# Routing weights spread by DMA and applied on GpSimd in a fused attention and mixture-of-experts block

### Which function is being tuned?

```python
x = x + tanh(g_xattn) * cross_attention(layernorm(x), ctx, mask)
xf = layernorm(x).reshape(-1, 128)
top_v, top_i = top_k(xf @ Wr + expert_bias, 2)
rw = zeros(T, 8).at[arange(T)[:, None], top_i].set(softmax(top_v))
h  = silu(einsum('td,edf->tef', xf, Wg)) * einsum('td,edf->tef', xf, Wu)
out = einsum('te,ted->td', rw, einsum('tef,efd->ted', h, Wd))
out = out + silu(xf @ Sg) * (xf @ Su) @ Sd
x = x + tanh(g_ffn) * out.reshape(x.shape)
```

### Which lines change?

The 0/1 matrix and the routing matmul go. VectorE no longer splits the weights into two parts; it writes them as fp32 into every twelfth column, TensorE transposes them to 96 rows, and VectorE copies these to SBUF. Eight DMAs per sequence copy each expert's row to 64 partitions, into buffers that the attention has finished with. GpSimd multiplies SiLU's output with them, and VectorE only by the up product. VectorE's hidden product moves from the front of a step to behind most of its other work; the late pieces of the third and fourth sequence get earlier steps, and GpSimd adds the output bias to all four inputs ahead of its loop.

```diff
-    "project": [15, 24, 34, 47], "residual": [15, 25, 35, 47], "ln2": [17, 27, 36, 48], "t2": [18, 28, 39, 49],
-    "x2h": [17, 27, 38, 49], "x2l": [18, 28, 39, 49], "logits": [19, 29, 41, 50], "sum": [19, 30, 41, 49], "first_pick": [20, 31, 44, 49], "pick": [22, 32, 45, 50],
-    "weights": [24, 34, 46, 52], "rt": [27, 35, 48, 54],
+    "project": [15, 24, 34, 44], "residual": [15, 25, 35, 44], "ln2": [17, 27, 36, 45], "t2": [18, 28, 39, 46],
+    "x2h": [17, 27, 38, 46], "x2l": [18, 28, 39, 46], "logits": [19, 29, 41, 47], "sum": [19, 30, 41, 47], "first_pick": [20, 31, 42, 48], "pick": [22, 32, 43, 48],
+    "weights": [24, 34, 44, 49], "rt": [27, 35, 45, 50],
...
+            def send_weights(b):
...
+                sp.wait_ge(drained, DRAIN[("rt", b)] + 1)
+                for e in range(E):
+                    half = slice(FE * (e % 2), FE * (e % 2 + 1))
+                    sp.dma_start(RWB[b][half, e // 2], RWT[RWC * e:RWC * e + 1, b % 2].unsqueeze(1).to_broadcast([1, FE, S])).then_inc(d_rw[b], 16)
...
+            def routed(n):
+                b, c = ffn_chunk(n)
+                if c == FC - 1:
+                    return
...
+                pool.wait_ge(silu_ready, n + 1)
+                if c == 0:
+                    pool.wait_ge(d_rw[b], 16 * E)
+                if n >= 2:
+                    pool.wait_ge(drained, DRAIN[("up", n - 2)] + 1)
+                pool.tensor_tensor(AR[:, n % 2], SL[:, n % 2], RWB[b][:, c], ALU.mult).then_inc(ar_ready, 1)
...
                 for b in due("residual", now):
                     pool.wait_ge(var2_ready, b + 1)
                     rstd(MV2, VE2, RS2, b, rs2_ready)
...
                     pool.tensor_tensor(EX[:, b], EULER[:], DM[:, b], ALU.pow).then_inc(ex_ready, 1)
+                if now >= CHUNKS:
+                    routed(now - CHUNKS)
...
-                step(v.tensor_tensor(RW[:, b], RA[:, b], RB[:, b], ALU.add))
-                step(v.tensor_copy(RHL[:, b, :, 0], RW[:, b]))
-                v.tensor_tensor(RHL[:, b, :, 1], RW[:, b], RHL[:, b, :, 0].bitcast(F32), ALU.subtract).then_inc(rhl_ready, 1)
...
+                v.tensor_tensor(RWX[:, b % 2, :, :, 0], RA[:, b], RB[:, b], ALU.add).then_inc(rw_ready, 1)
...
-                    v.wait_ge(rw_done, EC * b + c + 1)
-                    v.tensor_tensor(AR[:, n % 2], SL[:, n % 2], rw_bank[:], ALU.mult).then_inc(ar_ready, 1)
                     v.wait_ge(ar_ready, EC * b + c + 1)
                     v.tensor_tensor(HID[:, n % HR], AR[:, n % 2], bank[:], ALU.mult).then_inc(drained, 1)
...
             for now in range(CHUNKS + FFN):
-                if now >= CHUNKS:
-                    hidden(now - CHUNKS)
...
                 for b in due("weights", now):
                     route_weights(b)
+                if now >= CHUNKS:
+                    hidden(now - CHUNKS)
                 for b in due("rt", now):
...
             def routing_rows(b):
...
                 for t in range(NT):
-                    last = pe.transpose(bank[0:2 * E, P * t:P * t + P], RHL[:, b, t].rearrange("p m e -> p (m e)").bitcast(F32), ID[:])
+                    last = pe.transpose(bank[0:E * RWC, P * t:P * t + P], RWX[:, b % 2, t].rearrange("p e r -> p (e r)"), ID[:])
...
-                if c < EC:
-                    m = EC * b + c
-                    if m >= 1:
-                        pe.wait_ge(ar_ready, m)
-                    else:
-                        pe.wait_ge(at_ready, 2 * B - 1)
-                    pe.wait_ge(drained, DRAIN[("rt", b)] + 1)
-                    pe.matmul(rw_bank[:], SELE[:, 2 * c:2 * c + 2].rearrange("p e f -> p (e f)"), RWT[:, b], start=True, stop=True).then_inc(rw_done, 1)
```

More of the change, by code:

```diff
@@ L69 @@
 LAG = 2
+RWC = 12
 CHUNKS = CH * B
@@ L183, in build @@
         MIH = sb("MIH", [2 * H, H])
-        SELE0 = sb("SELE0", [2 * E, E])
-        SELE = sb("SELE", [2 * E, E, FE], F32R)
         WGUH = sb("WGUH", [D, 2, FC * P], F32R); WGUL = sb("WGUL", [D, 2, FC * P], F32R)
@@ L199, in build @@
         QH = sb("QH", [D, 2, S], F32R); QL = sb("QL", [D, 2, S], F32R)
-        QX = sb("QX", [KR + MR, QB, G, S], F32R)
+        QX = sb("QX", [P, QB, G, S], F32R)
         KF = sb("KF", [KR, 2, G, LK]); KS = sb("KS", [KR, 2, G, LK], F32R)
@@ L224, in build @@
         W1 = sb("W1", [P, B, NT]); W2 = sb("W2", [P, B, NT])
-        RA = sb("RA", [P, B, NT, E]); RB = sb("RB", [P, B, NT, E]); RW = sb("RW", [P, B, NT, E])
-        RHL = sb("RHL", [P, B, NT, 2, E], F32R)
-        RWT = sb("RWT", [2 * E, B, S], F32R)
+        RA = sb("RA", [P, B, NT, E]); RB = sb("RB", [P, B, NT, E])
+        RWX = sb("RWX", [P, 2, NT, E, RWC])
+        RWT = sb("RWT", [E * RWC, 2, S])
         AR = sb("AR", [P, 2, S])
+        RWB = [X[:].rearrange("p c t d -> p c (t d)")]
+        RWB += [QX[:, slot].bitcast(F32) for slot in (2, 1, 0)]
         SL, HID, OUT = XNT, PROB, XN
@@ L236, in build @@
         post = ps("post")
-        rw_bank, y_bank = acc[0], [pre, acc[1]]
+        y_bank = [pre, acc[1]]
         d_x = [sem(f"d_x{b}") for b in range(B)]
@@ L245, in build @@
         d_out = [sem(f"d_out{b}") for b in range(B)]
+        d_rw = [sem(f"d_rw{b}") for b in range(B)]
         pool_step = sem("pool_step")
@@ L258, in build @@
         xn2_ready = sem("xn2_ready"); x2l_ready = sem("x2l_ready"); lg_ready = sem("lg_ready")
-        dm_ready = sem("dm_ready"); rhl_ready = sem("rhl_ready")
+        dm_ready = sem("dm_ready"); rw_ready = sem("rw_ready")
         ar_ready = sem("ar_ready"); out_ready = sem("out_ready")
@@ L270, in build @@
         o_done = sem("o_done"); t2_done = sem("t2_done"); lg_done = sem("lg_done");
-        gate_done = sem("gate_done"); rw_done = sem("rw_done"); y_chunk = sem("y_chunk"); y_done = sem("y_done")
+        gate_done = sem("gate_done"); y_chunk = sem("y_chunk"); y_done = sem("y_done")
         last_hidden = sem("last_hidden")
-        PREP_MK, PREP_MI, PREP_MIH, PREP_SELE0, PREP_SEL, PREP_SELE, PREP_AI, PREP_AI2, PREP_WO, PREP_BVB = range(1, 11)
+        PREP_MK, PREP_MI, PREP_MIH, PREP_SEL, PREP_AI, PREP_AI2, PREP_WO, PREP_BVB = range(1, 9)
         CONST_ID, CONST_PAD, CONST_BD, CONST_RANK = 1, 2, 4, 5
@@ L324, in send_max @@
                                  MT[MR * g:MR * g + MR, b % 2, :].bitcast(F32)).then_inc(d_m[b], 16)
+            def send_weights(b):
+                if b == 0:
+                    sp.wait_ge(xb_ready, B)
+                    sp.wait_ge(xn_ready, NT * B)
+                else:
+                    sp.wait_ge(s_done, CH * (B - 1 if b == 1 else b if b == 2 else B))
+                sp.wait_ge(drained, DRAIN[("rt", b)] + 1)
+                for e in range(E):
+                    half = slice(FE * (e % 2), FE * (e % 2 + 1))
+                    sp.dma_start(RWB[b][half, e // 2], RWT[RWC * e:RWC * e + 1, b % 2].unsqueeze(1).to_broadcast([1, FE, S])).then_inc(d_rw[b], 16)
             sp.dma_start(WGU[:, 0, 0:EC * P].rearrange("d (e f) -> d e f", e=E), w_g.rearrange("e d f -> d e f")).then_inc(d_ffn, 16)
@@ L333, in _ @@
             send_q(1)
-            for now in range(CHUNKS):
+            for now in range(CHUNKS + FFN):
                 for b in due("q", now):
@@ L338, in _ @@
                     send_max(b)
+                for b in due("rt", now):
+                    send_weights(b)
             for b in range(B - 1):
@@ L389, in _ @@
             pool.dma_start(EB[:], on_all(e_bias, P)).then_inc(d_att, 16)
+            step(pool.memset(RWX[:], 0.0))
             for e in range(E):
@@ L414, in _ @@
             rstd(MV1, VE1, RS1, 3, rs1_ready)
-            residual_bias(0)
+            for b in range(B):
+                residual_bias(b)
+            def routed(n):
+                b, c = ffn_chunk(n)
+                if c == FC - 1:
+                    return
+                m = EC * b + c
+                pool.wait_ge(silu_ready, n + 1)
[4 more added lines that the diff above has]
+                pool.tensor_tensor(AR[:, n % 2], SL[:, n % 2], RWB[b][:, c], ALU.mult).then_inc(ar_ready, 1)
             for now in range(CHUNKS + FFN):
-                for b in due("project", now):
-                    if b + 1 < B:
-                        residual_bias(b + 1)
                 for b in due("residual", now):
@@ L739, in route_weights @@
                 step(v.tensor_tensor(RB[:, b], OH[:, b, 1], over_experts(W2[:, b]), ALU.mult))
-                step(v.tensor_tensor(RW[:, b], RA[:, b], RB[:, b], ALU.add))
-                step(v.tensor_copy(RHL[:, b, :, 0], RW[:, b]))
-                v.tensor_tensor(RHL[:, b, :, 1], RW[:, b], RHL[:, b, :, 0].bitcast(F32), ALU.subtract).then_inc(rhl_ready, 1)
+                if b >= 2:
+                    v.wait_ge(filled, DRAIN[("rt", b - 2)] + 1)
+                v.tensor_tensor(RWX[:, b % 2, :, :, 0], RA[:, b], RB[:, b], ALU.add).then_inc(rw_ready, 1)
             def finish_rows(b):
@@ L756, in _ @@
```

(14 more changed lines are left out.)

### Where does the old version spend its time?

How to read it: one execution, slowest core, us unless ns; L and a number is a source line. 1 busy time by engine, 2 the same in 40 slices (tenths; PEclk the granted TensorE clock), 3 DMA queues, 4 the chain that set the end, 5 groups by cost and what they waited for, 6 DMA issues and landing times.

```text
span 192.7 us, 2379 instructions
## 1 busy us (share of the span) xinstructions
PE 167.5 (87%) x746; PEld 110.7 (57%) x746; DVE 137.7 (71%) x383; ACT 71.7 (37%) x118; POOL 35.7 (19%) x58
## 2 busy tenths in 40 slices
PE   0289357899998979997999789999999999999994
PEld 0166234466545546664555445666687778767773
DVE  5859997284286796698599956744998996875452
ACT  4036797112125344555462437393212222121120
POOL 5559903020000520002004204200002020200000
PEclk9999965555599999999999999999999999999999
DMA  5941242000033000033000000000000010010011
GB/s 114 282 106 28 9 102 54 0 0 3 0 81 82 5 11 3 0 93 79 7 0 3 0 14 2 0 0 0 5 0 0 0 58 0 0 54 0 7 54 54
DMA packets 7916, 6.32 MB, mean 33 GB/s; under 512 B 3883, under 2 KB 5727, under 8 KB 7903
## 3 DMA queue, kind: packets, MB, share of 16 engines
q1 hardware_dynamic: 7183, 5.89, 12.0%
q0 software_dynamic: 288, 0.14, 1.1%
q10 hardware_dynamic: 432, 0.13, 0.3%
HBM read 2.55 MB, written 1.05 MB: 19 GB/s over the span
## 4 chain that ended last, share of the span: by engine, by line
PE 67%; DVE 25%; issue 4%; DMA 1%; POOL 1%; ACT 1%; DVEq 0%
PE acc L996 12%; PE sring L1034 7%; PE dring L1034 7%; DVE MX L645 7%; PE pre L1076 5%; PE dring L959 5%; PE sring L980 4%; PE acc L1076 4%; PE acc L1052 4%; PE dring L945 2%; PE sring L985 2%; DVE XN L588 2%; DVE ST L571 2%; PE sring L923 2%; DMA X<-in_x 1%
## 5 line engine op out<-in xcount | busy, mean ns | idle before, releaser
L996 PE MATMUL acc<-PROB,VBD 128*128 128x512 f32 (+1 forms) x80 | 42.8, 616 | 0.0
L645 DVE TENSOR_REDUCE MX<-dring 128x6 f32<-128x462 f32 (+1 forms) x48 | 26.2, 579 | 13.4 <-PE dring L959 13.2
L490 ACT ACTIVATE PROB<-sring 128x512 f32<-128x512 f32 (+1 forms) x40 | 23.5, 595 | 32.7 <-PE sring L980 18.4
L980 PE MATMUL sring<-QX,KX 104*128 104x512 f32 (+3 forms) x48 | 34.2, 740 | 0.8 <-DVE MT L661 0.8
L533 ACT ACTIVATE XNT<-sring 128x512 f32<-128x512 f32 x20 | 12.0, 599 | 43.1 <-PE sring L1034 40.5
L959 PE MATMUL dring<-KX,QX 96*128 96x308 f32 (+1 forms) x80 | 21.9, 382 | 4.3 <-DVE MX L645 3.9
L959 PEld LDWEIGHTS dring<-KX,QX 96*128 96x128 f32 x80 | 15.6, 235 | 14.1 <-DVE MX L645 8.7
L825 DVE TENSOR_TENSOR AR<-XNT,acc 128x512 f32<-128x512 f32 x16 | 11.0, 686 | 8.9 <-PE acc L1052 8.7
L980 PEld LDWEIGHTS sring<-QX,KX 104*128 104x128 f32 (+3 forms) x48 | 9.5, 200 | 12.3 <-issue 8.1
L368 POOL TENSOR_SCALAR VE<-MV 128x4 f32<-128x4 f32 x8 | 1.9, 234 | 70.1 <-DVE MV L574 70.1
L996 PEld LDWEIGHTS acc<-PROB,VBD 128*128 128x128 f32 (+1 forms) x80 | 13.2, 195 | 1.8 <-issue 0.7
(11 more groups left out here) (159 smaller groups left out, 313.1 us busy)
## 6 DMA issues: line engine op xcount, KB each, us to landing
QX<-QH SPq DMA_DIRECT2D x24, 64.0 KB, 2.0
X<-in_x SPq DMA_DIRECT2D x4, 256.0 KB, 4.3
QX<-QL SPq DMA_DIRECT2D x12, 64.0 KB, 2.0
out<-XN SPq DMA_DIRECT2D x3, 256.0 KB, 2.0
WGU<-in_L_ffn_Wg SPq DMA_DIRECT2D x1, 256.0 KB, 5.3
WGU<-in_L_ffn_Wu SPq DMA_DIRECT2D x1, 256.0 KB, 5.4
WD<-in_L_ffn_Wd SPq DMA_DIRECT2D x1, 256.0 KB, 3.0
out<-XN SPq DMA_DIRECT2D x2, 128.0 KB, 1.8
```

What stands on the lines that cost most here:

```text
L490: act.activation(PROB[0:rows, n % PR], sring[n % 2][0:rows, :], ACT.Exp, scale=DH ** -0.5).then_inc(exp_ready, 1)
L645: v.tensor_reduce(MX[:, b, n // 3, h0:h1], bank[:, 0:(h1 - h0) * LK].rearrange("p (h k) -> p h k", k=LK), AX.X, ALU.max).then_inc(drained, 1)
L980: last = pe.matmul(sring[n % 2][0:rows, :], KX[0:depth, b % QB, at:at + rows], QX[0:depth, b % QB, g], start=(k == 0), stop=(b > 0 and k = ...
L996: last = pe.matmul(acc[(2 * b + half) % 2][:], VBD[0:rows, b % QB, c, half], PROB[0:rows, n % PR], start=(c == 0), stop=(c == NC - 1))
```

### How long did it take before?

| what | value |
|---|---|
| time, median of 3 | 194.47 us |
| span of the profiled execution | 192.7 us |
| busy: TensorE, VectorE, ScalarE, GpSimd | 167.5, 137.7, 71.7, 35.7 us |
| TensorE busy, 130 to 180 us | 50.0 of 50.0 us |
| one half of the last normalisation on VectorE (L677, L679) | 1.75 + 0.43 us |
| sum of the router's logits (L720) | 0.23 us |
| first choice of expert, third sequence (143.93 to 145.46 us) | 1.5 us |
| second choice (146.10 to 147.37 us) | 1.3 us |
| weights of the two experts (149.12 to 150.69 us) | 1.6 us |
| residual and its statistics (152.03 to 154.03 us) | 2.0 us |
| inverse deviation on GpSimd (154.12 to 155.47 us) | 1.35 us |

### What did the forecast say?

TensorE was taken to bound the feed-forward stage. After the wait for chunk 4, its remaining 39.6 us would end about 1 us early; 2.2 to 2.5 us of waiting in steps 48 and 49 made it 1.5 us slower: 196.0 us, range 192.0 to 198.5.

### Did it help?

New time over old: 1.1147, so slower.

The changed kernel takes 217.66 us, the median of 4 executions (216.6 to 227.64), against 194.5 us for the kernel before on the same chip: a ratio of 1.1147, 95% interval 1.1065 to 1.1228. Executions that were longer at a lower granted clock, like this one, are left out of the ratios but not of the medians.

The account below looks back on a forecast made before the run.

Parts of the forecast that it names:

- the weight broadcasts: Copies of the weights before GpSimd's products: about 10 us of room before their use, so nothing counted for them.
- The chain of waits: VectorE and GpSimd in series, steps 41 to 44: chunk 4 ends near 152 us, not 144.0; roughly 10 us of waits.
- VectorE multiplies a chunk only after the step's other work: Feed-forward stage: VectorE's product comes late in its step, and steps 41 to 50 hold more other work; part of the price.
- The gain: TensorE, feed-forward stage: without the routing matmul 0.63 us freed in each of 16 routed chunks, 10.1 us in all.

### Why was the prediction wrong: the copies and a row of GpSimd adds were counted as free?

**The main cause is the copies.** The prediction said that the weight broadcasts had about 10 us before their use, and counted nothing for them; that step failed. The room was about right: GpSimd could have used the last sequence's weights from 200.26 us on, when SiLU's output for them was ready, 11.8 us after they lay in SBUF (188.5 us). But the eight copies took 21.5 us, until GpSimd's first product at 209.98 us, and TensorE stood still for 7.92 us and then ran at half clock for 5 us. With the copies left out the kernel takes 207.06 us instead of 217.66 us: about 10.6 of the 23 us. What makes them slow is that each reads one partition 64 times. With 64 different rows as the source, and the same bytes and targets, a copy is issued every 0.60 us instead of 1.95 us, lands in 2.4 us instead of 7.8 us, and the kernel takes 206.83 us. With the eight rows in neighbouring partitions a copy goes out every 4.6 us and the kernel takes 271.2 us.

**A term was missing.** GpSimd now adds the output bias to all four inputs in a row ahead of its loop, and the prediction gives this no time. The row lasts 4.95 us and falls on VectorE's normalisation of the last input, whose four instructions then take 3.98 us where they took 2.06 us beside two adds. TensorE waits 3 us behind it and runs at 0.58 of full clock for the next 12 us. With the copies left out and the adds spread as before, the kernel takes 201.51 us instead of 207.06 us (its ratio to the kernel before is 1.0213 instead of 1.0633, 8 us), and the feed-forward stage begins at 128.21 us instead of 135.40 us, as before the change. The Trainium skill, SBUF — State Buffer, section "Who interferes with whom", says that a VectorE instruction in a two-port mode and a GpSimd instruction share a port pair, and that the one that comes second is blocked for the whole instruction; the longest single normalisation took 1.305 us here, the median 0.34 us, and one GpSimd add 1.27 us. That fits, but no trace here shows in which mode the normalisation ran.

**The chain of waits was sized rightly, its aftermath was not.** The prediction added up that with the earlier steps chunk 4 would end near 152 us instead of 144.0 us, that TensorE would wait for it at the routing transposes of step 45, and that the waits would come to roughly 10 us. With the copies left out and the adds spread, so that the stage begins where it did, chunk 4 ends at 151.70 us, and TensorE waits 4.55 us there; its six waits behind VectorE's products (0.32, 1.97, 0.93, 4.55, 1.67 and 1.20 us) sum to 10.6 us. So with the two terms taken out that it had not counted, the prediction is nearly met: the profiled execution took 198.29 us, against a forecast of 196.0 us (the other three took 200.99 to 202.47 us). It had carried every duration over at full clock. After the wait of 4.55 us the granted clock is 0.50 from 151.8 to about 154.5 us, and matmuls there take up to twice as long, which by an estimate from these two numbers costs 1.3 us. The rest of the 2.3 us, and why the other executions took longer, was not taken apart.

**The step "VectorE multiplies a chunk only after the step's other work" did not set the price.** With both products at the front of their step the kernel without copies takes 206.96 us, against 207.06 us: TensorE no longer waits behind the products, but 6.15 us and 4.59 us for the weights that it transposes in steps 45 and 50, 10.7 us in all where it was 10.5 us. The steps to which the late pieces were moved matter more. With the old steps (and the products in front, the adds spread, no copies) it takes 194.94 us instead of 201.51 us; by the ratios, 1.0015 and 1.0213, that is 4 us.

**The gain was real.** Routed chunks come 2.28 to 2.29 us apart without the routing matmul, against 2.91 us, as predicted. It is spent again: even with the copies out, the adds spread and the steps old, the kernel is no faster (ratio 1.0015, interval 0.995 to 1.008), because the last sequence's late pieces keep GpSimd and VectorE from delivering the products in time: four waits sum to 5.8 us, the longest of 3.11 us, and for 6 us behind that one TensorE runs at little over half clock. Whether steps exist that keep the gain was not tried. All kernels here without the slow copies weight by other values than the routing's, so it is not shown either how fast the change is once the right weights are spread quickly.

### What carries over to other kernels?

Price a broadcast by DMA by what its source can be read at: here 64 reads of one 2 KB row took three times as long as 64 reads of different rows, and more where the rows of successive copies lay side by side. An operation that moves to GpSimd can be charged twice, by its own duration and by what it holds up on VectorE, so see what stands beside it in the timeline, also where it is "only" moved earlier. When TensorE has no slack, a wait can cost more than itself: ask in the windows what the granted clock does behind it.

### What did the runs show of the hardware that was not expected?

- Reading one partition sets the pace of a copy: 128 KB of 64 reads of one row went out every 4.6 us with the rows of successive copies in neighbouring partitions, every 1.95 us with them twelve partitions apart, and every 0.60 us with 64 different rows.
- A VectorE normalisation of 128x128 took 0.34 us in the median and up to 1.305 us beside GpSimd's adds, while these kept their 1.27 us.
- After waits of 3 to 8 us TensorE's granted clock was between 0.50 and 0.58 of full speed (near the lower level of 1.2 GHz) for 2.7 to 12 us: 0.58 from 74 to 86 us behind the adds, 0.50 from 151.8 to about 154.5 us with the adds spread, 0.52 from 157 to 163 us with the old steps, and, from 212 to 217 us behind the copies of the changed kernel, 0.50. Behind shorter waits it went either way: after two of 1.67 and 1.20 us it stayed at 1.00 (no copies, adds spread), and after two of 1.67 and 1.22 us it was 0.55 for 2.6 us (copies of 64 rows). The windows of the changed kernel (stretch, its length, TensorE's busy time, granted clock, DMA share, GB/s):

```profile
204.00:212.00 8.00, 0.20 (x1) 0.70 0.59 96
212.00:217.00 5.00, 4.88 (x16) 0.50 0.13 47
```
